# Four small factors moved to ScalarE, a maximum moved behind a split, and the first input in two transfers

## What was changed

Three edits, all in the first stage. The four products that make klf (two of 96x48, two of 96x48 as 4x12) are issued by ScalarE, as copies with a scale for each partition, between its high parts of y(6) and y(7) of the step before; the copy of er now also waits for them. VectorE's maximum over cheb rows, which stood between nmean and kx's low parts, comes behind these low parts, ahead of the Newton iteration. The load of batch 0's x is two transfers of four node tiles each, and TensorE begins its first products after the first of them.

```diff
-                        sp.dma_start(xf[:, 0], x_b[0]).then_inc(s_x[0], 16)
+                        for h in range(2):
+                            sp.dma_start(xf[:, 0, 4 * h:4 * h + 4], x_b[0, :, 4 * h:4 * h + 4]).then_inc(s_x[0] if h else s["c0"], 16)
...
                             dve.wait_ge(s["erep"], p + 1)
+                            wait(dve, s["klf"], 4 * p)
                             nc.vector.tensor_copy(er[:, :, :], p_e[0:HC, 64:96].rearrange("p (h u) -> p h u", h=2)).then_inc(s["er"], 1)
                             dve.wait_ge(s["er"], p + 1)
-                            wait(dve, s["klh"], p)
-                            wait(dve, s["kll"], p)
-
-                            for h in range(2):
-                                nc.vector.scalar_tensor_tensor(klf[:, h, 0:48], w2r[:, :], 1.0, er[:, h, 12:13].broadcast_to([HC, 48]),
-                                                               ALU.mult, ALU.mult).then_inc(s["klf"], 1)
-                                nc.vector.scalar_tensor_tensor(klf[:, h, 64:112].rearrange("p (g u) -> p g u", g=4),
-                                                               er[:, h, 0:12].unsqueeze(1).broadcast_to([HC, 4, T]), 1.0,
-                                                               w3r[:, 0:1].unsqueeze(2).broadcast_to([HC, 4, T]),
-                                                               ALU.mult, ALU.mult).then_inc(s["klf"], 1)
-
                             wait(dve, s["kh"], 2 * p)
...
-                                    cheb_max(2 * par, d)
...
                             vt_, vu = divmod(i - V0, 2)
+                            cheb_max(2 * par, d)
                             if vu == 1:
                                 v_combine(vt_, V_T1)
...
+                        def kl_factors(p):
+                            act.wait_ge(s["er"], p + 1)
+                            wait(act, s["kll"], p)
+                            for h in range(2):
+                                nc.scalar.activation(klf[:, h, 0:48], w2r[:, :], ACT.Copy, scale=er[:, h, 12:13]).then_inc(s["klf"], 1)
+                                nc.scalar.activation(klf[:, h, 64:112].rearrange("p (g u) -> p g u", g=4),
+                                                     er[:, h, 0:12].unsqueeze(1).broadcast_to([HC, 4, T]), ACT.Copy,
+                                                     scale=w3r[:, 0:1]).then_inc(s["klf"], 1)
...
                             y_high(p, 6)
+                            kl_factors(i)
                             y_high(p, 7)
...
-                        pe.wait_ge(s["c0"], 32)
+                        pe.wait_ge(s["c0"], 48)
+                        u_products(0, 0, 0, 0, NT // 2)
                         pe.wait_ge(s_x[0], 16)
-                        u_products(0, 0, 0)
+                        u_products(0, 0, 0, NT // 2, NT)
```

## What the kernel has to compute

```python
def _ln_c(v, eps=1e-6):
    m = jnp.mean(v, axis=1, keepdims=True)
    s = jnp.var(v, axis=1, keepdims=True)
    return (v - m) / jnp.sqrt(s + eps)

# conv, xp = transpose(x, (0, 1, 3, 2)), K = 3 Chebyshev orders
lhs_t = jnp.einsum('bnft,n->btf', xp, U1) @ U2
rhs_t = jnp.einsum('f,bnft->bnt', U3, xp)
prod_t = jnp.einsum('btn,bnu->btu', lhs_t, rhs_t)
E = jax.nn.softmax(jnp.einsum('tu,buv->btv', Ve, jax.nn.sigmoid(prod_t + be)), axis=1)
x_tat = jnp.einsum('bnft,btu->bnfu', xp, E)
lhs_s = jnp.einsum('bnft,t->bnf', x_tat, W1) @ W2
rhs_s = jnp.einsum('f,bnft->btn', W3, x_tat)
prod_s = jnp.einsum('bnt,btm->bnm', lhs_s, rhs_s)
S = jax.nn.softmax(jnp.einsum('nm,bmv->bnv', Vs, jax.nn.sigmoid(prod_s + bs)), axis=1)
rhs_c = jnp.einsum('kij,bij,bift->kbjft', cheb, S, x_tat)
out = jax.nn.relu(jnp.einsum('kbjft,kfo->bjot', rhs_c, Theta))

x = x + out                      # conv of _ln_c(x)
t = tokens(x)
x = t + ffn(_ln_t(t))            # base linear layer + top-2 of 10 low-rank experts
```

## Where the time went without the edit

| | |
|---|---|
| median of 3 runs | 2827.61 us (2823.21 to 2828.19) |
| profiled execution | 2822.13 us, span 2820.3 us |
| TensorE busy | 2741.4 us (97%) |
| VectorE busy | 2082.5 us (74%) |
| ScalarE busy | 1496.6 us (53%) |
| GpSimd busy | 1823.0 us (65%) |
| granted TensorE clock, mean | 0.993 |

### Profiler output for the unedited kernel

How to read it: one execution, slowest core, us unless ns; L and a number is a source line. 1 busy time by engine, 2 the same in 40 slices (tenths; PEclk the granted TensorE clock), 3 DMA queues, 4 the chain that set the end, 5 groups by cost and what they waited for, 6 DMA issues and landing times. The chain is left out here.

```text
span 2820.3 us, 56101 instructions
## 1 busy us (share of the span) xinstructions
PE 2741.4 (97%) x21448; PEld 1894.3 (67%) x21448; DVE 2082.5 (74%) x3361; ACT 1496.6 (53%) x2099; POOL 1823.0 (65%) x1534
## 2 busy tenths in 40 slices
PE   7999989999999999999999999999999999978999
PEld 6776656666767666676766667766667676655665
DVE  6899967777777777777777777777777777878552
ACT  5777755555555555555555555555555555532221
POOL 3343346777677777677777767777767777745553
PEclk9999999999999999999999999999999999999999
DMA  6555565564555555454556455555545554563331
GB/s 233 197 192 188 189 201 160 149 186 132 184 172 145 175 153 177 142 180 144 171 146 188 130 184 173 150 173 153 179 142 178 146 171 142 147 182 99 99 95 51
DMA packets 573858, 451.03 MB, mean 160 GB/s; under 512 B 25174, under 2 KB 516822, under 8 KB 573598
## 3 DMA queue, kind: packets, MB, share of 16 engines
q1 hardware_dynamic: 571278, 438.78, 50.9%
q0 software_dynamic: 2320, 8.76, 0.9%
HBM read 378.25 MB, written 69.21 MB: 159 GB/s over the span
## 5 line engine op out<-in xcount | busy, mean ns | idle before, releaser
L1591 PE MATMUL p_l<-vt_split,sig 128*128 128x512 f16 x5376 | 1215.3, 380 | 5.8 <-PEq L317 5.8
L1591 PEld LDWEIGHTS p_l<-vt_split,sig 128*128 128x128 f16 x5376 | 517.9, 98 | 569.0 <-issue 10.7
L1195 POOL TENSOR_TENSOR sig<-z,sig 128x512 f16<-128x512 f32 x381 | 544.7, 1451 | 499.2 <-ACT sig L1465 494.3
L1613 PE MATMUL p_d<-y_split,p_split 128*128 128x192 f16 x9216 | 794.8, 247 | 8.1 <-DVE p_split L1295 8.1
L1613 PEld LDWEIGHTS p_d<-y_split,p_split 128*128 128x128 f16 x9216 | 766.0, 98 | 25.3 <-DVE p_split L1295 9.1
L1291 DVE SCALAR_TENSOR_TENSOR p_k<-cheb_tile,fac,p_c 128x1024 f32<-128x1024 f32 x384 | 479.0, 1275 | 307.0 <-PE p_c L1600 304.1
L1295 DVE TENSOR_TENSOR p_split<-p_k,p_split 128x1024 f16<-128x1024 f32 x384 | 592.9, 1544 | 3.4 <-ACT p_split L1475 3.4
L1475 ACT ACTIVATE p_split<-p_k 128x1024 f16<-128x1024 f32 x384 | 404.3, 1053 | 260.7 <-DVE p_k L1291 252.1
L1453 ACT ACTIVATE z<-z 128x1024 f32<-128x1024 f32 x126 | 132.2, 1050 | 337.0 <-DVE z L1282 337.0
L1465 ACT ACTIVATE sig<-z 128x512 f16<-128x512 f32 x381 | 218.0, 619 | 87.5 <-POOL z L1206 81.9
L889 PE MATMUL p_y<-kx,xt 96*128 96x288 f16 x1536 | 204.7, 286 | 20.4 <-DVE kx L588 13.1
(11 more groups left out here) (257 smaller groups left out, 3396.7 us busy)
## 6 DMA issues: line engine op xcount, KB each, us to landing
cheb_tile<-in_cheb SPq DMA_DIRECT2D x384, 512.0 KB, 4.9
share<-in_bs SPq DMA_DIRECT2D x128, 512.0 KB, 3.5
y_scratch<-yt SPq DMA_DIRECT2D x128, 288.0 KB, 2.3
y_split<-y_scratch SPq DMA_DIRECT2D x128, 288.0 KB, 5.1
xf<-in_x SPq DMA_DIRECT2D x16, 768.0 KB, 6.9
cheb_rows<-in_cheb SPq DMA_DIRECT2D x24, 512.0 KB, 4.8
x_res<-in_x SPq DMA_DIRECT2D x128, 96.0 KB, 2.1
x_scratch<-hold SPq DMA_DIRECT2D x128, 96.0 KB, 1.7
```

Of the source, the lines that this page charges most:

```text
L1195: nc.gpsimd.tensor_tensor(sig[:, par, f, 1], src, sig[:, par, f, 0], ALU.subtract).then_inc(s_lo, 1)
L1591: last = nc.tensor.matmul(p_l[:, bank], sig[:, par, f, w, t * P:(t + 1) * P], vt[:, v, x, t], start=(start and t == 0 and w == 0 and x == ...
L1613: last = nc.tensor.matmul(p_d[:, j % 2, 0:C], pkx[:, w, k, t], yx[:, bp, t, m, k * C:(k + 1) * C], start=(t == 0 and k == 0 and w == 0 and ...
```

## Forecast, written ahead of the run

The prediction took the chain over ScalarE's squares and VectorE's Newton links, for which TensorE waits, as what counts in the first stage. Sum: 4.2 - 0.8 + 0.3 + 0.9 = 4.6 us, so 2823.0 us, range 2817.5 to 2828.5 us.

## Timing with the edit

Run time stayed within half a per cent, up by 0.40%.

The kernel became slower: 2837.8 us median (2826.05 to 2840.64, 20 runs) against 2823.32 us (2821.39 to 2833.38, 20 runs), ratio 1.0040 (95% interval 1.0033 to 1.0047). The forecast was 2823.0 us with a range of 2817.5 to 2828.5 us.

What follows compares the result with a forecast made beforehand.

Steps and rivals of the forecast that it cites:

- the wait for kx: First stage: TensorE's wait for kx's low parts, 13.1 us in 14 steps, isn't simply won; later waits follow for dg, yt.
- The shorter steps, 0.38 us in 11 of 15: First-stage steps: y's first tile comes sooner, VectorE's 0.40 us idle in mid-Newton goes; 0.38 us in 11 steps, 4.2 us.
- The four steps with a V combination, 0.2 us lost in each: Steps forming V's combinations: er comes late, ScalarE's factors precede yt and push the copies of x; 0.8 us lost altogether.
- ScalarE's four factors, estimated at 0.85 us: The klf products on ScalarE: 0.85 us, estimated from its 0.21 us for a 12x12 operation elsewhere.
- A stall of klf (1.93 us) that another VectorE operation may inherit: VectorE's klf, 1.93 us, mostly a stall ending with GpSimd's operation at 256.52 us; another VectorE operation may inherit it.
- The last transition, 0.3 us gained: Last transition, where TensorE waits longest for kl: a gain of about 0.3 us.
- The start, 0.9 us gained by loading x in halves: Kernel start: with half of x earlier, about 0.9 us of TensorE's 2.71 us of computing overlaps the transfer.
- The level: Whole kernel: the forecast time of 2823.0 us, after a gain of 4.6 us, just inside 0.2%.

Runs made afterwards that it cites:

- the two filled kernels: Unread products between y(1) and y(2) in every step from 1 to 15: in the changed kernel 2821.05 us; in the kernel before with only the maximum moved 2819.8 us.

## Afterwards

### Why the prediction was wrong: right links, and a clock taken as fixed

**The main cause.** The moved maximum made TensorE's clock fall. Before, TensorE waited in front of the first tile of y, y(0), and three tiles (4.88 us of products) followed without a stop. After, it waits 0.74 to 1.13 us between y(1) and y(2), and behind y(2)'s 1.65 us come tiny products that wait for dg (the last result of VectorE's Newton chain) and a 0.31 us pause. Right behind that pause the granted clock fell to 0.50, 1.2 GHz, three times in the profiled execution: in steps 11 and 13, for about 13.7 us each, and in step 15, for about 10 us. In its profiled execution the kernel before fell once before 380 us, at another place (behind a wait for kl at 369 us), for some 3.4 us. With the maximum alone moved back the kernel took 2826.1 us at clock 0.993; with only the maximum moved, 2837.0 us; and with the changed kernel's order kept, and unread products put into the wait of each step (the filled kernel below), 2821.1 us. The last shows that the time went by the clock: the order of every engine is that of the changed kernel, and undisturbed steps are as long as there.

**What a fall costs.** Timed from dg's product to the next step's, step 12 took 28.29 us (266.33 to 294.62), where undisturbed plain steps of the same trace took 21.69 us: 6.6 us. Step 14 took 28.04 us, 6.35 us more. Behind dg of step 15 the next fixed point, the first products with the tile share, came after 13.87 us (368.81 to 382.68), where before, at full clock, it took 9.50 us (356.92 to 366.42): 4.4 us. Together that is 17.3 us, and 2838.4 us less 17.3 us is 2821.1 us, what the filled kernel took. The three groups of run times six microseconds apart fit different counts of falls; that isn't shown, since only one execution has a trace. The kernel before isn't quite free of it: one of its runs took 2833.17 us at clock 0.989.

**Step by step:**

- *The step that failed: TensorE's remaining idle time counted as free.* I had argued that the wait for kx would turn into another wait, and then didn't ask where that one would lie. The clock stood at 1.00 throughout the first stage before, and I took that as given for another order. The term missing is the falls, +17.3 us. The rest of the sum was forecast at -4.6 us. At dg of step 11, before any fall, the changed kernel was 0.73 us ahead (266.33 against 267.06 us); over the whole execution the rest comes to -1.0 us (16.3 us between the spans, less 17.3 us), and by the filled kernel to -1.9 us (2821.05 against 2822.97 us). That is the right way, and less than half the size.
- *The shorter steps, 0.38 us in 11 of 15.* The mechanism was right, the count was not. Undisturbed plain steps went from 22.07 to 21.69 us, since VectorE no longer idles in mid-Newton for y's high part. But only steps 3, 4, 5, 8 and 10 show it, and by the filled kernel also 12 and 14. Steps 1, 2, 6 and 15 lost 1.38, 0.57, 0.51 and 0.48 us. In steps 2 and 15 VectorE copies er late (ahead of step 2 behind a maximum over W, for example), ScalarE's factors hold back its high part of y(7) and then its copies of x, and TensorE waits 0.67 and 1.07 us for those; with only the maximum moved, step 2 was short (21.70 us). Step 1 gave back what the start had won (below). Step 6 took 22.63 us with only the maximum moved, too, so there the factors can't be the whole of it: in that trace VectorE's first product for klf grew from 1.01 to 1.89 us.
- *The four steps with a V combination, 0.2 us lost in each.* They took 22.46, 23.12, 23.12 and 23.11 us against 22.50, 23.17, 23.17 and 23.17 us: no loss. The copies of x do come late there, as I had said, and TensorE waits up to 1.1 us for them, but the step is no longer for it.
- *ScalarE's four factors, estimated at 0.85 us.* They took 0.32 to 0.34 us each and about 1.0 us together. The Trainium skill, page "ScalarE: Activation LUTs", section "What ACT_TABLE_LOAD costs", states a fixed part for an ACTIVATE and one more for each pointer operand; by its figures 48 elements with one pointer come to an estimate of 319 ns, and the trace, at 317 to 337 ns, agrees.
- *A stall of klf (1.93 us) that another VectorE operation may inherit.* One did: the longest of kf's products went from 1.58 to 2.47 us, its median stayed at 0.75 us.
- *The last transition, 0.3 us gained.* TensorE's wait for kl there went from 1.89 to 1.27 us. From dg of step 15 to those products it took 11.77 us before and 11.29 us with the maximum put back, at full clock: 0.48 us gained.
- *The start, 0.9 us gained by loading x in halves.* dg's product of batch 0 came 1.21 us earlier (21.16 instead of 22.37 us). TensorE starts at 6.09 us and never stops for x's second half: its first products run 2.75 us without a gap. But in step 1 it is gone again: dg's product came at 43.85 us, against 43.68 us before.
- *The level.* The 2823.0 us rested on a median of three runs, 2827.61 us, less 4.6 us. In 20 runs the kernel before took 2823.32 us, so the forecast time was that of the kernel before, and the same 4.6 us off the better median would have been 2818.7 us.

**What each part is worth.** The moved maximum: -3.2 us without falls (2819.8 against 2822.97 us). Factors and split load together: +1.3 us by the two filled kernels (2821.05 - 2819.8), +3.1 us by the kernel with the maximum put back. If the load is worth -1.2 us, the factors cost an estimated 2.5 to 4.3 us. The load and the factors weren't run each by itself, so their split is not shown.

**Where the account ends.** Shown is that the wait between y(1) and y(2) is needed: filled in every step, it no longer brings the clock down in mid-stage. That the pause at dg is needed too is argued only from where the falls began: in the four traces with this wait left open (the changed kernel, the maximum alone moved, it put back in four steps, five steps filled) all eight falls up to step 15 began in the first tile behind that pause, and no run took the pause away. Why the clock falls in one such step and not in the next, and in differing steps from run to run, stays open: the same 1.13 us wait stood in steps 7 and 9 without a fall.

The Trainium skill, page "TensorE: Matmul & The Clock Gate", section "A second HAM failure mode: psum-queue depth-cycling", tells of a kernel whose TensorE idles shortly and often between groups of products, and whose clock swings between its two levels. The runs agree that short waits can bring the clock down; that there be many of them isn't enough, since with the maximum put back TensorE idled more (25.48 us of 320) and the clock stayed at 1.00. The same page of the Trainium skill, section "HAM oscillation — how this bites in real kernels", points to long idle gaps as the thing to look for; here no wait before the first fall's y(3) was longer than 1.13 us in its step, and the measurement decides.

### What to carry to other kernels

When a wait of TensorE is removed and another takes its place, ask which idle times it now stands beside: here a short one, 1.65 us of work away from the next, cost 17.3 us by the clock, where the shorter steps gave back about 3. Look at the granted clock and at the spread of the run times before the engines' rows; equal steps between groups of times (here six microseconds) hint at a count of events. A few unread products in a wait are a cheap test of such a cause: here the time went down by 16.75 us when work was added and no wait or order was changed.

### What the hardware showed that was not expected

- The granted clock fell in mid-stage with TensorE busy 297.66 to 302.52 us of 320 (the four kernels that lost by it, slow products counted), and stayed at 1.00 with 294.52 us busy where the waits lay apart.
- All seven falls in mid-stage, in four traces, lasted 13.6 to 13.7 us (worked out from the mean clock of 1 us windows), although TensorE had next to no idle time in them (12.00 us busy of 12.00 in one). Falls at the stage's end lasted 3.4 us (the kernel before) to about 10 us (the changed kernel).
- One moved instruction of 1.20 us widened the spread of the run times from 12 us (before, 20 runs) to 33 us (the maximum alone moved, 10 runs).
